# Graph attention over 212,500 edges: 29 of 1661 gathers move from GpSimd to the queues of SyncE and ScalarE

## The chip, the cores and the metric

The kernel runs on one core of one Trainium2 chip. The metric is the device time of one execution in microseconds. The core has TensorE (PE, matmuls; its weight loads are listed as PEld), VectorE (DVE), ScalarE (ACT), GpSimd (POOL) and SyncE (SP); ACT, POOL and SP also issue DMA transfers, and all transfers run on the core's 16 DMA engines.

## The reference, cut to what matters

One layer of a graph network, all float32, for 12,500 nodes of 256 features. Layer norm; then a graph attention with 8 heads over 212,500 edges (sorted by their destination), beside a mixing block with an MLP; the two are added; then a layer of 8 experts. The part around the change is the attention:

```python
h = jnp.einsum('ni,hif->hnf', x, W)
s_src = jnp.einsum('hnf,hf->hn', h, a_src)
s_dst = jnp.einsum('hnf,hf->hn', h, a_dst)
ea = (s_src[:, src] + s_dst[:, dst]).T
ea = jnp.where(ea > 0, ea, NEG_SLOPE * ea)
m = jax.ops.segment_max(ea, dst, num_segments=num_nodes)
ea = jnp.exp(ea - m[dst])
s = jax.ops.segment_sum(ea, dst, num_segments=num_nodes)
ea = ea / (s[dst] + EPS)
wf = hn[src] * ea[:, :, None]
out = jax.ops.segment_sum(wf, dst, num_segments=num_nodes)
```

`hn[src]` is a gather: every edge needs the row of its source node.

## The kernel before, in words

**Stages.** Three stages with a barrier between them. The node stage writes a table in DRAM: one row of 272 numbers (1088 bytes) for a node, 256 features and 16 scores. The edge stage works through the edges. The expert stage comes last.

**Edge stage.** The edges are cut into 1661 chunks of 128; 16 chunks make a group, and there are 104 groups. The rows of a group go into one of three buffers, `rows` (128 edges by 16 chunks by 272 numbers). All gathers are POOL's, in order (`edges_pool`, L1220): one indirect DMA for a chunk, 128 rows of the table, whose numbers stand in a column of `srcix`. Before a chunk of group k, POOL waits until the matmuls of the same chunk of group k - 3 have read the buffer (the count `sum`). When all rows of a group are there, ACT copies their 16 scores out (`copy_scores`, L1318), PE turns them (L1266, L1267), DVE masks, scans and subtracts maxima (`edge_scores`), ACT takes the exponential (`exp_scores`, L1324), PE turns it back (L1273), ACT copies the weights (`copy_weights`, L1329), DVE multiplies the rows by them (`weigh`, L1430), and PE sums the rows of equal destinations by a matmul with a 0/1 matrix (`sums`, L1284, two matmul records for a chunk). Three PSUM banks take the sums in turn, and ACT copies each out (`copy_sums`, L1338). At the end of a group ACT issues two transfers of the sums (L1363, L1365) and the score copy of a later group.

**What sets the order.** Each engine has its program written out by hand, group after group: `edges_pool`, `edges_tensor`, `edges_vector`, `edges_scalar`, `edges_sync`. In four places of each group a step of other work is taken, `beside()`: first the moments of the mixing block, then its MLP for supertiles of 512 nodes (13 steps each), then from group 92 on the merging of sums that cross a chunk's border. `beside()` takes the same number of steps on every engine, so the engines stay in step by it.

**SP's queue** in the edge stage: the edges' node numbers for a group two ahead (`edge_ids`, L1230, two transfers), which wait until DVE has read the older numbers; one number loaded from SBUF into a register and a branch on it (L1243; a rare case with transfers of its own), and a count `far` that ACT's `copy_sums` waits for two groups later (L1253); and in the steps beside, the MLP's transfers: `m_xt` (L1003) waits for PE, `xm_d` (L1008) waits for DVE, and `m_xs` (L1020) follows. In the expert stage SP loads numbers into registers and issues transfers at addresses worked out from them (`fetch`, L2151, L2157, L2160); L2151 and L2160 read DRAM.

Of the kernel before, what the change touches and what calls it, by code (L numbers as in the profile page):

```python
# [7 lines left out]
F32 = mybir.dt.float32  # L8
I32 = mybir.dt.int32
BF16 = mybir.dt.bfloat16  # L10
# [4 lines left out]
P = 128  # L15
# [8 lines left out]
KD = D // P  # L24
TILES = -(-N_NODES // P)
N_PAD = TILES * P
ST = 4
SUPERS = [(s, min(ST, TILES - s)) for s in range(0, TILES, ST)]
NS = len(SUPERS)
GH, GF = 8, 32  # L30
ROW = D + 2 * GH
CB = 16
GROUPS = -(-N_EDGES // (P * CB))
BLOCKS = -(-GROUPS * CB // P)
CHUNKS = BLOCKS * P
REAL = -(-N_EDGES // P)
# [17 lines left out]
NR = 3  # L54
# [76 lines left out]
class Sems:  # L131
    def __init__(self, nc):
# [9 lines left out]

        self.a_w, self.a_x, self.a_xt, self.a_h = new("a_weights_in"), several("a_x_in", NXB), several("a_xt_in", NXB), several("a_h_out", NXB)
        self.wcat, self.a_zero = new("wcat_ready"), new("frag_zeroed")
# [121 lines left out]
class Bufs:  # L266


    def __init__(self, nc, a, out):
        self.a, self.out = a, out  # L270
        dram = lambda name, shape: nc.dram_tensor(name, shape, F32, kind="Internal").ap()
# [19 lines left out]
        self.norm = A("norm", [P, 2, TILES], F32)  # L291
        self.far, self.anyfar, self.islast = A("far", [1, CHUNKS], I32), A("anyfar", [1, GROUPS], I32), A("islast", [P, CHUNKS], BF16)
        mark = nc.sbuf_base
# [39 lines left out]
        self.sdm, self.d1, self.d2, self.ea, self.fm = (A(f"g_{n}", [P, P], F32) for n in ("sdm", "d1", "d2", "ea", "fm"))  # L333
        self.wgt = A("g_w", [P, P], F32)
        mark_mlp = nc.sbuf_base

# [10 lines left out]
        self.m_hn, self.m_xs = (A(n, [P, ST, D], F32) for n in ("m_hn", "m_xs"))  # L347
        self.m_hnt, self.m_hid, self.m_st = A("m_hnt", [P, KD, ST * P], F32), A("m_hid", [P, MT, ST * P], F32), A("m_st", [P, ST, 16], F32)

# [861 lines left out]


def edges_pool(p, S, B, groups):
    for k in groups:
        b = k % NR
        for j in range(min(CB, REAL - k * CB)):
            col = k * CB + j
            if k >= NR:
                p.wait_ge(S.sum, (k - NR) * CB + j + 1)
            p.indirect_dma_start(out=B.rows[b][:, j, :], out_offset=None, in_=B.table[:, :],  # L1220
                                 in_offset=bass.IndirectOffsetOnAxis(ap=B.srcix[:, col:col + 1], axis=0)).then_inc(S.rows_in[b], 16)


# [8 lines left out]

def edges_sync(sp, S, B):
    beside = Beside(mix_sync(sp, S, B), mlp_sync(sp, S, B), merge_sync(sp, S, B))
    for k in range(GROUPS):
        if NR <= k + 2 < GROUPS:
            edge_ids(sp, S, B, k + 2)
        for _ in range(3):
            beside()

        b = k % 2
        sums = 16 * CB * (k // 2)
        is_wide = sp.value_load(B.anyfar[0:1, k:k + 1], min_val=0, max_val=1)  # L1243
        with sp.If(is_wide > 0):
            sp.wait_ge(S.a_zero, 32)
            sp.wait_ge(S.ev, CB * (k + 1))
            for j in range(CB):
                at = sp.value_load(B.far[0:1, k * CB + j:k * CB + j + 1], min_val=FAR + NEAR, max_val=NOT_WIDE)
                sp.dma_start(B.frag[bass.ds(at, P - NEAR), :], B.fout[b][NEAR:P, j, :], cond=at < NOT_WIDE,
                             bounds_check="skip_entire_dma").then_inc(S.far[b], 16)  # L1250
                sp.wait_ge(S.far[b], sums + 16 * (j + 1))
        with sp.Else():
            sp.sem_inc(S.far[b], 16 * CB)  # L1253
        beside()
    for _ in beside.steps:
        pass
# [54 lines left out]
def edges_scalar(a, S, B):  # L1311
    beside = Beside(mix_scalar(a, S, B), mlp_scalar(a, S, B), merge_scalar(a, S, B))

    def copy_scores(k):
        r, b = k % NR, k % 2
        a.wait_ge(S.rows_in[r], 16 * (CB * (k // NR) + min(CB, REAL - k * CB)))
        a.wait_ge(S.tsc, max(k - 1, 0))
        a.activation(B.sc_e[b][:, :, :].rearrange("p j (c h) -> p j c h", h=GH),  # L1318
                     B.rows[r][:, :, D:ROW].rearrange("p c (j h) -> p j c h", h=GH), ACT.Copy).then_inc(S.sce, 1)
# [22 lines left out]
    copy_weights(0)  # L1342
    copy_scores(1)
    for k in range(GROUPS):
        more, early = k + 1 < GROUPS, k + 2 < GROUPS
        copy_sums(k, 0)
        beside()
        copy_sums(k, 1)
        if early:
            exp_scores(k + 1)  # L1350
        beside()
        if early:
            copy_weights(k + 1)
        elif more:
            copy_scores(k + 1)
        copy_sums(k, 2)
        beside()
        copy_sums(k, 3)
# [7 lines left out]
        if k + 3 < GROUPS:  # L1366
            copy_scores(k + 2)
        beside()
    for _ in beside.steps:
# [986 lines left out]
def sync_program(sp, S, B):  # L2356
    nodes_sync(sp, S, B)
    barrier(sp, S, 1)
    for k in range(NR):
        edge_ids(sp, S, B, k)  # L2360
    edges_sync(sp, S, B)
    barrier(sp, S, 2)
    late(route_sync(sp, S, B), experts_sync(sp, S, B))
    for q in range(NF):
        sp.wait_ge(S.e_x1[q], max(stored_to(r) for r in range(q, len(ROUNDS), NF)))
    for u in range(NOUT):
        sp.wait_ge(S.x_y[u], 32 * len(range(u, SLOTS, NOUT)))
# [38 lines left out]
```

## Time and profile before

| | |
|---|---|
| median of 3 runs | 3269.79 us (3268.51 to 3273.8) |
| the profiled execution | 3275.46 us |
| its span in the profile | 3274.2 us |
| busy: PE, PEld | 2662.3 us (81%), 2075.5 us (63%) |
| busy: DVE, ACT, POOL | 2014.8 us (62%), 1551.8 us (47%), 2246.2 us (69%) |
| granted clock of PE, mean of the span | 0.916 |

Busy time is a share of the whole span, over stages with different limits. An engine's idle time is put down to what ended it: an engine and its line, a DMA, or "issue" where the profile shows nothing that it waited for. The issuing of a transfer is listed on a queue (SPq, ACTq, POOLq) and is not counted as busy, nor are loads of registers. The time of an issue is not the time of the transfer; "landing" is that from the issue to the arrival.

### The profile page before, as it was taken

To read this page: it belongs to the slowest core of one execution; us is meant where nothing else is said; L and a number is where in the kernel's file an instruction comes from. 1 tells how busy PE (TensorE), PEld (TensorE's weight loads), DVE (VectorE), ACT (ScalarE), POOL (GpSimd) and SP (SyncE) were. 2 spreads that over 40 slices of the span, in tenths; PEclk is the share of its full clock that TensorE was granted. 3 is DMA by queue.
4 is the path that set the end of the run, shared out by engine and by line. 5 is a ranking of instruction groups with operands and counts; after the bars stand their busy time and mean duration, and the time that the engine had idled before them with its cause. 6 is when DMAs were issued, how large, how long until landed. Compare 5 with 4: busy or idle time off the path is not lost.

```text
span 3274.2 us, 42149 instructions
## 1 busy us (share of the span) xinstructions
PE 2662.3 (81%) x11566; PEld 2075.5 (63%) x11566; DVE 2014.8 (62%) x5421; ACT 1551.8 (47%) x3381; POOL 2246.2 (69%) x2200
## 2 busy tenths in 40 slices
PE   8657776888888888988889886656289998899998
PEld 6545555565665666656666565444168886778887
DVE  7445567676776766767767676776655564453222
ACT  5335543544555555555555554333155444444443
POOL 0277777777777777777777777774677776776445
PEclk9879988999999999999999998777589999999999
DMA  8797766566665666666656666554877676666553
GB/s 276 241 297 205 197 179 167 161 173 178 170 183 163 169 184 173 169 173 172 179 162 176 175 164 174 161 162 111 288 193 165 158 160 150 138 134 147 95 88 56
DMA packets 399208, 561.97 MB, mean 172 GB/s; under 512 B 72714, under 2 KB 319520, under 8 KB 398795
## 3 DMA queue, kind: packets, MB, share of 16 engines
q0 software_dynamic: 124704, 298.62, 35.6%
q1 hardware_dynamic: 197033, 171.49, 18.4%
q10 hardware_dynamic: 77161, 88.52, 10.4%
q8 instruction: 99, 1.62, 0.2%
q14 instruction: 211, 1.72, 0.2%
HBM read 403.25 MB, written 170.61 MB: 175 GB/s over the span
## 4 chain that ended last, share of the span: by engine, by line
PE 55%; POOL 13%; DMA 12%; issue 8%; ACT 7%; DVE 4%; ACTq 0%; SPq 0%; POOLq 0%; DVEq 0%
PE bank L1284 21%; DMA rows<-table,srcix 9%; PE bank L1083 7%; PE bank L2198 6%; PE bank L2185 6%; POOL rows L1220 5%; PE bank L1072 5%; POOL out L2274 3%; POOL sorted_d L1724 3%; PE bank L1045 2%; DMA out<-x_y,x_dest 2%; PE bank L853 1%; PE bank L593 1%; PE bank L594 1%; ACT L1324 1%
## 5 line engine op out<-in xcount | busy, mean ns | idle before, releaser
L1220 POOL DMA_INDIRECT rows<-table,srcix x1661 | 1597.5, 962 | 506.0 <-issue 347.0
L1284 PE MATMUL bank<-rows,onehot 128*128 128x272 f32 x3328 | 929.8, 427 | 56.0 <-ACT fout L1338 50.8
L1338 ACT ACTIVATE fout<-bank 128x272 f32<-128x272 f32 x1664 | 640.2, 397 | 574.6 <-PE bank L1284 529.1
L1284 PEld LDWEIGHTS bank<-rows,onehot 128*128 128x128 f32 x3328 | 668.5, 208 | 242.8 <-ACT fout L1338 76.7
L1430 DVE TENSOR_TENSOR rows<-rows,bank 128x1024 f32<-128x1024 f32 x416 | 484.1, 1213 | 173.5 <-ACT rows L1329 173.2
L2274 POOL DMA_INDIRECT out<-x_y,x_dest x210 | 338.6, 1613 | 247.4 <-DMA out<-x_y,x_dest 185.3
L2185 PE MATMUL bank<-x_int,x_w1c 128*128 128x256 f32 x1680 | 388.0, 385 | 24.2 <-issue 21.9
L2198 PE MATMUL bank<-e_w,x_ht 128*128 x1680 | 386.9, 384 | 5.8 <-issue 2.9
L2185 PEld LDWEIGHTS bank<-x_int,x_w1c 128*128 128x128 f32 x1680 | 322.7, 193 | 72.7 <-issue 28.3
L2223 ACT ACTIVATE x_ht<-bank,x_b1c 128x256 f32<-128x256 f32 x420 | 173.9, 470 | 369.1 <-PE bank L2185 369.0
L2198 PEld LDWEIGHTS bank<-e_w,x_ht 128*128 128x128 f32 x1680 | 315.0, 192 | 49.6 <-issue 9.9
L1072 PE MATMUL bank<-m_hnt,fc_w 128*128 128x512 f32 (+1 forms) x600 | 287.8, 604 | 23.9 <-ACT m_hid L1188 23.8
L1083 PE MATMUL bank<-fc_w,m_hid 128*128 128x256 f32 x1176 | 268.2, 379 | 0.0
L1266 PE MATMUL bank<-ident,sc_e 128*128 128x128 f32 x104 | 38.8, 373 | 277.3 <-ACT sc_e L1318 267.9
L1403 DVE SCALAR_TENSOR_TENSOR g_sdm<-notself,bank 128x128 f32<-128x128 f32 x104 | 29.9, 288 | 360.9 <-PE bank L1267 360.0
L1318 ACT ACTIVATE sc_e<-rows 128x256 f32<-128x256 f32 x104 | 43.3, 416 | 430.6 <-DMA rows<-table,srcix 410.4
L1083 PEld LDWEIGHTS bank<-fc_w,m_hid 128*128 128x128 f32 x1176 | 223.5, 190 | 32.8
L1724 POOL DMA_INDIRECT sorted_d<-e_hn,e_row x196 | 193.3, 986 | 65.0 <-issue 58.8
L1395 DVE TENSOR_TENSOR onehot<-bank,loc 128x2032 f32<-128x2032 f32 x104 | 235.7, 2266 | 0.2
L1266 PEld LDWEIGHTS bank<-ident,sc_e 128*128 128x128 f32 x104 | 16.6, 159 | 317.5 <-ACT sc_e L1318 306.4
L2251 DVE TENSOR_TENSOR x_y<-bank,x_b2c 128x512 f32<-128x512 f32 x105 | 72.3, 689 | 213.3 <-PE bank L2198 213.3
L1072 PEld LDWEIGHTS bank<-m_hnt,fc_w 128*128 128x128 f32 x600 | 119.2, 200 | 120.6 <-issue 75.9
(376 smaller groups left out, 3250.2 us busy)
## 6 DMA issues: line engine op xcount, KB each, us to landing
frag<-fout ACTq DMA_DIRECT2D x104, 544.0 KB
x_in<-sorted_d SPq DMA_DIRECT2D x105, 260.0 KB, 3.2
rows<-table,srcix POOLq DMA_INDIRECT x1661
x_b2c<-in_L_ffn_b SPq DMA_DIRECT2D x105, 128.0 KB, 3.8
frag<-in_x ACTq DMA_DIRECT2D x1, 13416.0 KB
table<-hr SPq DMA_DIRECT2D x24, 544.0 KB, 4.0
xs<-in_x SPq DMA_DIRECT2D x24, 512.0 KB, 6.1
xg<-in_x SPq DMA_DIRECT2D x24, 512.0 KB, 6.3
```

The source lines that it names most:

```text
L1072: t = pe.matmul(bank[own[m % 2]][:, 0:n * P], B.mw1[:, kk, m * P:(m + 1) * P], B.m_hnt[:, kk, 0:n * P], start=(kk == 0), stop=(kk == KD - 1))
L1083: t = pe.matmul(bank[own[i // 2]][:, i % 2 * D:(i % 2 + 1) * D], B.m_hid[:, m, i * P:(i + 1) * P], B.mw2[:, m, :], start=(m == 0), stop=(m ...
L1220: p.indirect_dma_start(out=B.rows[b][:, j, :], out_offset=None, in_=B.table[:, :], in_offset=bass.IndirectOffsetOnAxis(ap=B.srcix[:, col:c ...
L1284: pe.matmul(B.banks[2 + c % 3][:, 0:ROW], B.onehot[k % 2][:, j, :], B.rows[k % NR][:, j, :], start=True, stop=True).then_inc(S.sum, 1)
L1338: a.activation(B.fout[k % 2][:, j, :], B.banks[2 + c % 3][:, 0:ROW], ACT.Copy).then_inc(S.ev, 1)
L1395: v.tensor_tensor(B.onehot[b][:, :, 0:P - 1], B.banks[0][:, 2 * P:3 * P - 1].unsqueeze(1).to_broadcast([P, CB, P - 1]), B.loc[:, k * CB:(k ...
L1430: v.tensor_tensor(h, h, w.unsqueeze(3).to_broadcast([P, n, GH, GF]), ALU.mult).then_inc(S.wgh, 1)
L1724: p.indirect_dma_start(out=B.sorted_d[:, :], out_offset=bass.IndirectOffsetOnAxis(ap=B.e_row[:, j, at:at + 1], axis=0), in_=B.e_hn[r % NH] ...
L2185: t = pe.matmul(out, B.w1c[u][:, k, m * P:(m + 1) * P], B.gt[u][:, k, :], start=(k == 0), stop=(k == KD - 1))
L2198: t = pe.matmul(bk[BANKS_OUT[u]][:, i * D:(i + 1) * D], B.ht[u][:, m, i * P:(i + 1) * P], B.w2[:, bass.ds(ex * HT + m, 1), :], start=(m == ...
L2223: a.activation(B.ht[u][:, m, :], B.banks[BANKS_H[m * 2 // HT]][:, m % 2 * ET:(m % 2 + 1) * ET], ACT.Gelu, bias=B.b1c[w][:, m:m + 1]).then_ ...
L2274: p.indirect_dma_start(out=B.out[:, :], out_offset=bass.IndirectOffsetOnAxis(ap=B.dest[j % (NOUT + 1)][:, i:i + 1], axis=0), in_=B.y[j % N ...
```

## The change

Of the 104 groups, 20 (6, 11, ... 101) have their last chunk, and 9 (12, 23, ... 100) their last chunk but one, gathered by another queue than POOL's: the 20 by SP, the 9 by ACT. The node numbers of these 29 chunks are loaded into SBUF by three transfers at the start of the edge stage. In its steps SP loads eight of a chunk's numbers at a time into registers and issues eight transfers of one row, from the table into a side buffer of 128 rows (one for each of the two queues); it issues 7 rows in each of its four steps of a group. ACT does the same with 3 rows in each of five places between its copies. When all 128 rows are in, one transfer copies the side buffer into the chunk's place in `rows`; the next chunk's first row waits until that copy has landed. ACT's score copy waits for the copy as well as for the gathers that POOL still does. Semaphores of the node stage are used again for the new counts, the numbers share the memory of `far`, and a tile of statistics, `m_st`, becomes narrower to make room for the side buffers.

```diff
+SIDE_LOAD, SIDE_EVERY, SIDE_STEP = 8, (5, 11), (7, 3)
+SIDE = [list(range(every + 1, GROUPS - 2, every)) for every in SIDE_EVERY]
+SIDE_ENGINE = (mybir.EngineType.SP, mybir.EngineType.Activation)
...
-        self.far, self.anyfar, self.islast = A("far", [1, CHUNKS], I32), A("anyfar", [1, GROUPS], I32), A("islast", [P, CHUNKS], BF16)
+        self.far_ids, self.anyfar, self.islast = A("far_and_side_ids", [P, CHUNKS], I32), A("anyfar", [1, GROUPS], I32), A("islast", [P, CHUNKS], BF16)
+        self.far = self.far_ids[0:1, :]
...
+        self.side = several("side_rows", 2, [P, ROW])
...
+def pooled(k):
+
+    return [j for j in range(min(CB, REAL - k * CB)) if not any(k in SIDE[w] and j == CB - 1 - w for w in range(2))]
+
+
+def pooled_to(k):
+
+    return sum(16 * len(pooled(g)) for g in range(k % NR, k + 1, NR))
+
+
 def edges_pool(p, S, B, groups):
     for k in groups:
         b = k % NR
-        for j in range(min(CB, REAL - k * CB)):
+        for j in pooled(k):
             col = k * CB + j
             if k >= NR:
                 p.wait_ge(S.sum, (k - NR) * CB + j + 1)
@@ -1221,6 +1238,59 @@
                                  in_offset=bass.IndirectOffsetOnAxis(ap=B.srcix[:, col:col + 1], axis=0)).then_inc(S.rows_in[b], 16)
 
...
+def load_side_ids(sp, S, B):
+    for w, i in ((0, 0), (0, SIDE_BLOCK), (1, 0)):
+        n = min(len(SIDE[w]) - i, SIDE_BLOCK)
+        first = (SIDE[w][i] * CB + CB - 1 - w) * P
+        ids = B.far_ids[32 * (1 + i // SIDE_BLOCK + 2 * w):32 * (1 + i // SIDE_BLOCK + 2 * w) + 1, 0:n * P]
+        sp.dma_start(ids.rearrange("o (n e) -> o n e", e=P),
+                     bass.AP(B.src.tensor, first, [[P, 1], [SIDE_EVERY[w] * CB * P, n], [1, P]])).then_inc(S.side_id, 16)
+
+
+def side_rows(e, S, B, w, i):
+    if i < len(SIDE[w]):
+        e.wait_ge(S.side_out[w], side_out_to(w, i))
+        e.wait_ge(S.side_id, SIDE_IDS)
+        for p in range(0, P, SIDE_LOAD):
+            _, nodes = B.nc.values_load_multi_w_load_instructions(
+                side_ids(B, w, i)[:, p:p + SIDE_LOAD], engines=[SIDE_ENGINE[w]], min_val=0, max_val=N_PAD - 1,
+                skip_runtime_bounds_check_because="a node of the graph")
+            for j, node in enumerate(nodes, p):
+                e.dma_start(B.side[w][j:j + 1, :], B.table[bass.ds(node, 1), :]).then_inc(S.side_in[w][i % len(S.side_in[w])], 16)
+                if j % SIDE_STEP[w] == SIDE_STEP[w] - 1:
+                    yield
+
+
+def side_chunk(e, S, B, w, k):
+    i = SIDE[w].index(k)
+    e.wait_ge(S.side_in[w][i % len(S.side_in[w])], side_in_to(w, i))
+    e.wait_ge(S.sum, (k - NR + 1) * CB)
+    e.dma_start(B.rows[k % NR][:, CB - 1 - w, :], B.side[w][:, :]).then_inc(S.side_out[w], 16)
+
...
 def edges_sync(sp, S, B):
+    side = side_rows(sp, S, B, 0, 0)
     beside = Beside(mix_sync(sp, S, B), mlp_sync(sp, S, B), merge_sync(sp, S, B))
     for k in range(GROUPS):
         if NR <= k + 2 < GROUPS:
             edge_ids(sp, S, B, k + 2)
+        if k + 1 in SIDE[0]:
+            for _ in side:
+                pass
+            side_chunk(sp, S, B, 0, k + 1)
+            side = side_rows(sp, S, B, 0, SIDE[0].index(k + 1) + 1)
         for _ in range(3):
             beside()
+            next(side, None)
 
         b = k % 2
         sums = 16 * CB * (k // 2)
@@ -1252,6 +1329,7 @@
         with sp.Else():
             sp.sem_inc(S.far[b], 16 * CB)
         beside()
+        next(side, None)
     for _ in beside.steps:
         pass
...
     def copy_scores(k):
         r, b = k % NR, k % 2
-        a.wait_ge(S.rows_in[r], 16 * (CB * (k // NR) + min(CB, REAL - k * CB)))
+        a.wait_ge(S.rows_in[r], pooled_to(k))
+        for w in range(2):
+            if k in SIDE[w]:
+                a.wait_ge(S.side_out[w], side_out_to(w, SIDE[w].index(k) + 1))
         a.wait_ge(S.tsc, max(k - 1, 0))
...
+    side = side_rows(a, S, B, 1, 0)
     for k in range(GROUPS):
         more, early = k + 1 < GROUPS, k + 2 < GROUPS
+        if k + 2 in SIDE[1]:
+            for _ in side:
+                pass
+            side_chunk(a, S, B, 1, k + 2)
+            side = side_rows(a, S, B, 1, SIDE[1].index(k + 2) + 1)
         copy_sums(k, 0)
+        next(side, None)
         beside()
         copy_sums(k, 1)
         if early:
             exp_scores(k + 1)
+        next(side, None)
         beside()
         if early:
             copy_weights(k + 1)
         elif more:
             copy_scores(k + 1)
         copy_sums(k, 2)
+        next(side, None)
         beside()
         copy_sums(k, 3)
...
         if k + 3 < GROUPS:
             copy_scores(k + 2)
+        next(side, None)
         beside()
...
     for k in range(NR):
         edge_ids(sp, S, B, k)
+    load_side_ids(sp, S, B)
     edges_sync(sp, S, B)
     barrier(sp, S, 2)
```

## Rows read from the trace of the kernel before

**Rows 1.** The page, costliest groups: busy us, mean ns of one, idle before.

```profile
L1220 POOL DMA_INDIRECT rows<-table,srcix x1661 | 1597.5, 962 | 506.0 <-issue 347.0
```

**Rows 2.** The view of line L1220: ns min/median/max, first and last start.

```profile
L1220 POOL DMA_INDIRECT rows<-table,srcix x1661: 942/946/1948, 153.3 to 2255.5; - x185
```

**Rows 3.** Windows: length; busy of L1220, then of PE, PEld, DVE, ACT, POOL; clock, DMA.

```profile
153.30:2256.50 2103.20, 1597.47 (x1661) 0.91 0.64 179
...
600.00:1800.00 1200.00, 1043.63 (x4125) 764.42 (x4125) 866.83 (x1983) 630.25 (x1377) 910.84 (x950) 0.95 0.62 173
```

**Rows 4.** Waits of POOL: us in total, times, longest us.

```profile
POOL rows L1220 <- issue: 347.0, 1139, 0.3
...
POOL rows L1220 <- PE bank L1284: 159.0, 522, 0.3
```

**Rows 5.** Waits of ACT, 600 to 1800 us: us in total, times, longest us.

```profile
ACT fout L1338 <- PE bank L1284: 319.0, 275, 5.3
ACT sc_e L1318 <- DMA rows<-table,srcix: 161.0, 40, 8.0
...
ACT fout L1338 <- SPq L1253: 2.7, 4, 1.9
```

**Rows 6.** Windows from 150 us: gathers of L1220 (POOL), then matmuls of L1284 (PE).

```profile
150.00:1000.00 850.00, 642.31 (x672) 0.90 0.68 191
...
150.00:1800.00 1650.00, 1249.49 (x1305) 0.93 0.65 182
...
150.00:1000.00 850.00, 352.42 (x1264) 250.99 (x1264) 0.90 0.68 191
...
150.00:1800.00 1650.00, 698.86 (x2544) 499.86 (x2544) 0.93 0.65 182
```

**Rows 7.** Timeline of SP's queue in the expert stage: start us, us, issue.

```profile
2701.34 0.35 SPq L2160 DMA_DIRECT2D x_b2c<-in_L_ffn_b  x1
2707.67 0.37 SPq L2151 DMA_DIRECT2D x_in<-sorted_d  x1
2708.81 0.50 SPq L2157 DMA_DIRECT2D x_b1c<-x_b  x1
2709.51 0.46 SPq L2160 DMA_DIRECT2D x_b2c<-in_L_ffn_b  x1
```

**Rows 8.** Timeline of SP's queue in the edge stage.

```profile
1038.93 0.59 SPq L1230 DMA_DIRECT2D dsr<-in_dst  x1
1039.57 0.59 SPq L1230 DMA_DIRECT2D dsr<-in_src  x1
```

**Rows 9.** The page, DMA issues: KB each, median us from issue to landing.

```profile
x_in<-sorted_d SPq DMA_DIRECT2D x105, 260.0 KB, 3.2
```

**Rows 10.** Waits of SP, 153 to 2290 us: us in total, times, longest us.

```profile
SPq L1003 <- PE bank L1045: 648.2, 24, 37.8
SPq L1008 <- DVE m_x L1141: 556.2, 25, 47.5
SPq L809 <- PE bank L853: 213.6, 22, 41.8
SPq L1480 <- DVE mg_first L1642: 167.9, 3, 65.2
SPq L1230 <- DVE notself L1389: 70.7, 11, 20.3
SPq L1003 <- DVE wqa L976: 38.1, 1, 38.1
SPq L1474 <- DMA last_d<-fout: 31.3, 1, 31.3
```

**Rows 11.** Timeline of ACT and its queue, at 1044 and 2269 us.

```profile
1044.25 0.42 ACT L1318 ACTIVATE sc_e<-rows 128x256 f32<-128x256 f32 x1 [1.65 <-DMA rows<-table,srcix]
...
2269.41 0.38 ACT L1329 ACTIVATE rows<-bank 128x256 f32<-128x256 f32 x1 [0.53 <-PE bank L1274]
2269.42 0.33 ACTq L1363 DMA_DIRECT2D frag<-fout  x1
```

More of the change, by code:

```diff
@@ L141, in __init__ @@
         self.ix_hot, self.ix_hist, self.ix_sums = new("ix_hot_ready"), new("ix_histogram"), new("ix_sums")
-        self.a_w, self.a_x, self.a_xt, self.a_h = new("a_weights_in"), several("a_x_in", NXB), several("a_xt_in", NXB), several("a_h_out", NXB)
+        self.a_w, self.a_x, self.a_xt, self.a_h = new("a_weights_and_side_ids_in"), several("a_x_in", NXB), several(
+            "a_xt_in_and_side_out", NXB), several("a_h_out_and_side_rows_in", NXB)
+        self.side_id, self.side_out, self.side_in = self.a_w, self.a_xt[0:2], (self.a_h, self.a_xt[2:3])
         self.wcat, self.a_zero = new("wcat_ready"), new("frag_zeroed")
@@ L269, in __init__ @@
     def __init__(self, nc, a, out):
-        self.a, self.out = a, out
+        self.nc, self.a, self.out = nc, a, out
         dram = lambda name, shape: nc.dram_tensor(name, shape, F32, kind="Internal").ap()
@@ L347, in __init__ @@
         self.m_hn, self.m_xs = (A(n, [P, ST, D], F32) for n in ("m_hn", "m_xs"))
-        self.m_hnt, self.m_hid, self.m_st = A("m_hnt", [P, KD, ST * P], F32), A("m_hid", [P, MT, ST * P], F32), A("m_st", [P, ST, 16], F32)
+        self.m_hnt, self.m_hid, self.m_st = A("m_hnt", [P, KD, ST * P], F32), A("m_hid", [P, MT, ST * P], F32), A("m_st", [P, ST, 12], F32)
         nc.sbuf_base = mark_mlp
@@ L1221, in edges_pool, with side_out_to, side_in_to, side_ids @@
                                  in_offset=bass.IndirectOffsetOnAxis(ap=B.srcix[:, col:col + 1], axis=0)).then_inc(S.rows_in[b], 16)
+SIDE_IDS = 64 + 16 * 3
+SIDE_BLOCK = CHUNKS // P
+def side_out_to(w, i):
+    return 16 * len(range(w, len(LOADED), NXB)) + 16 * i
+def side_in_to(w, i):
+    sems = (NXB, 1)[w]
+    begun = (len(range(i % NXB, NS, NXB)), len(range(2, len(LOADED), NXB)))[w]
+    return 16 * begun + 16 * P * (i // sems + 1)
+def side_ids(B, w, i):
+    part = 32 * (1 + i // SIDE_BLOCK + 2 * w)
+    at = i % SIDE_BLOCK * P
+    return B.far_ids[part:part + 1, at:at + P]
+def load_side_ids(sp, S, B):
[22 more added lines that the diff above has]
+    e.dma_start(B.rows[k % NR][:, CB - 1 - w, :], B.side[w][:, :]).then_inc(S.side_out[w], 16)
 def edge_ids(sp, S, B, k):
```

## The prediction

> **What bounds the kernel now.** I begin with the costliest groups of the page: one gather line of GpSimd (POOL), L1220, is busy for 1597.5 us and idle for 506.0 us ahead of its instructions, more than any other group [rows 1]. The line's own view says that it runs from 153.3 to 2255.5 us [rows 2]: that is the edge stage. Busy and idle together are 2103.5 us, and the window from the first gather to the end of the last is 2103.2 us long [rows 3]. So the stage is one unbroken string of 1661 gathers, 2103.5 / 1661 = 1.266 us apart. The list of waits must tell whether anything holds POOL back: its idle time is 1139 gaps "issue" and 522 gaps "PE", and the longest of either is 0.3 us [rows 4]. A gap of 0.3 us that is the same after both is POOL's own pause, and not a wait for a free buffer of rows. Compare TensorE (PE): between 600 and 1800 us it is busy for 1043.6 of 1200 us [rows 3]; a high share, but ScalarE (ACT) waits there 161.0 us for rows that a gather brings [rows 5].
>
> How far POOL is ahead comes from counting. A chunk's buffer is free again when its two matmuls of L1284 are done. By 1000 us there are 672 gathers and 1264 / 2 = 632 chunks summed: 40 of 48 buffers taken, 8 in hand; by 1800 it is 1305 against 1272, 15 in hand [rows 6]. So POOL can go faster by 10 us (8 x 1.266) before a buffer stops it, and from then on the rest must keep up at the new pace.
>
> **What the change removes.** 29 gathers leave POOL: 29 x 1.266 = 36.7 us of an unbroken string, all on the path. The pace falls from 2103.5 / 104 = 20.23 to (2103.5 - 36.7) / 104 = 19.87 us for one group. Next in line is the loop of PE, ACT and VectorE (DVE). In 600 to 1800 us, 59.3 groups, ACT waits 161.0 us for rows, 2.7 us in a group [rows 5], and must give up only 0.36 of them. PE has (1200 - 1043.6) / 59.3 = 2.6 us idle in a group. So this loop can follow. The bytes are the same, only in smaller pieces, and the DMA engines are at a share of 0.62 [rows 3]. I cost the 29 further copies from buffer to buffer, of 136 KB each, at nothing on the transfer side.
>
> **What it adds on SP.** Each of 20 chunks costs SP 128 row transfers, 16 loads of eight numbers, one copy and two waits for landings. No row of before shows a transfer of one row of the table. The nearest is an issue of SP at an address from a register: 0.35 us (L2160, one row of DRAM), with 0.20 us between the end of the issue ahead and its start (2709.31 to 2709.51) [rows 7]. That gap holds the address and a wait. Two issues with neither are 0.05 us apart (L1230) [rows 8]. A row has the address and no wait, so I take 0.15 + 0.35 = 0.50 us; bounds 0.40 (0.05 and 0.35) and 0.66 (0.20 and the 0.46 of the slower issue). A load: from the end of L2151 to the start of L2157 it is 0.77 us (2708.04 to 2708.81), of which 0.20 is the address and wait again: 0.57 us for a number [rows 7]. A load of eight lies between this 0.57 and 8 x 0.57 = 4.6; I take 0.57, because it is one step that asks for eight neighbouring words. A landing takes 3.2 us from the issue (x_in, the nearest gather-like row) [rows 9]; two per chunk, of which the rows' one is partly past when SP comes to it. Sum for a chunk: 64 + 9.1 + 0.4 + 3.2 to 6.4 = 77 to 80 us. Bounds: 51 + 9.1 + 0.4 = 61 and 84 + 73 + 7 = 164 us.
>
> Is there room? From 153 to 2290 us SP waits 648.2 + 556.2 + 213.6 + 167.9 + 70.7 + 38.1 + 31.3 = 1726 us [rows 10]; the other 411 us are its own work, 20 us in five groups. Five groups at the new pace last 99.4 us, so a chunk may take **79 us**. My sum lies just on it. SP gives up nearly all its idle time and hence its lead. Queued behind its rows are the numbers of the next group (L1230), the loads and stores of the MLP (L1003, L1008, L1020), the `far` counts for which ACT has already waited four times [rows 5], and the copy of the side rows, for which ACT's score copy now waits. SP comes to an iteration some 5 us ahead of the score copy in the tightest places (1038.93 against 1044.25) [rows 8, 11]; a step of 7 rows takes 4 us of that. Such a copy comes late by a few us, once in five groups, and 5 x 2.7 us of ACT's slack and the buffers in hand take it.
>
> The Trainium skill ("DMA: Bandwidth & Descriptors", Rules for kernel authors and Anatomy of one DMA) says to coalesce many small transfers, as one under 64 KB pays mostly overhead, and gives about 2.0 us fixed for each. Paid in turn that would be an estimated 256 us for a chunk, and SP would be far too slow. The trace speaks against paying it in turn: SP issues its next transfer 0.64 us after the one ahead [rows 8], while a landing takes 3.2 us.
>
> **What it adds on ACT.** Nine chunks, 15 rows in a group while one is under way (43 steps of 3, in 8.6 of 11 groups): 15 x 0.50 + 1.9 x 0.57 = 8.6 us of issuing in a group. ACT is idle for (1200 - 630.3) / 59.3 = 9.6 us in a group [rows 3], and its queue issues while the engine computes (an issue at 2269.42 inside the activation from 2269.41) [rows 11]. So the rows mostly hide behind the copies that are already queued. They show where the queue has just waited itself: behind the score copy, and between the exponential and the weights' copy; 3 x 0.50 to 2.1 us (with a load) at each, against 2.7 us of slack and another 319.0 / 59.3 = 5.4 us of waits for PE's sums [rows 5]. Nine waits for its own copy: 3.2 us less the 1.7 us of four copies that run meanwhile, 1.5 us; 19 of 59 groups have no wait for rows to cover it, so 9 x 1.5 x 19/59 = 4 us. A gain on ACT is excluded, since nothing leaves it.
>
> Loading the numbers (three transfers, once) lies in the 20 us (16 x 1.266) in which the first group is gathered and costs nothing; the narrower statistics tile costs nothing either. Uncovered, the three issues would cost 2 us.
>
> **Sum.** The profiled execution takes 3275.5 us, 5.7 above the median of 3269.8. Against it: 3275.5 - 36.7 + 4 = 3242.8. Against the median, for which I forecast: 3237; with some 3 us for late copies, **3240 us**.
>
> **The rivals.**
> A, POOL stays the bound: the sum, 3240, own range 3229 to 3262 (the full 36.7 with 4 us of spread below; four fifths of it lost above). For it: the unbroken string. Chance 0.56.
> B, SP becomes the bound, and it is slower. Place: SP's rows and loads between two copies. From 79 us a chunk every us more costs 20 us, and at 79 + 36.7/20 = 81 us the gain is gone. With rows at 0.55 us and a load of eight at twice one load it is 70.4 + 18.2 + 0.4 + 6.4 = 95 us, 16 over, and the time 3240 + 320 = 3560; with 84 us it is 3340. For it: my sum has no room. Against it: rows and loads need no check and no wait, which the rows that I priced them by have. Chance 0.22. The Trainium skill ("Runtime: NRT & Kernel Launch", Instruction fetch mechanics) gives about 200 ns for each register that a load fills, also in bulk. By it eight take 1.4 us more than one, an estimated 22 us for a chunk, and the time would be some 3680; no row here shows a load of several numbers.
> C, ACT's rows stretch the loop: 2 x 2.1 us exposed in 78% of the groups is 3.3 us on average, 0.6 over the 2.7 of slack; 104 x 0.6 = 62, so 3300. For it: PE waits for ACT already. Against: it has 5.4 us more of waits for sums. Chance 0.12.
> D, the relief is not used: POOL gains its 8 to 15 buffers and then waits for sums, as late copies take what it saved; 3270. Against: ACT waits for rows in 40 of 59 groups. Chance 0.10.
>
> **How the numbers follow.** About 0.2% is what a measurement of this kernel can tell from no change. A is faster, B and C slower, D the same: 0.56, 0.10, 0.34. The range runs from 3229 to 3345: it takes A, C, D and the mild part of B; what is left out, loads or rows much dearer than one shown, is under 2 in 10.
>
> **What would show it.** Right: 1632 gathers still 1.27 us apart with no gap over 0.3, ending near 2220; SP's waits nearly gone; rows 0.5 us apart on SP. Wrong: POOL gaps of several us released by PE (a buffer not free), score copies that wait for the copied side rows, SP issuing without a pause and ACT waiting for `far` counts (B), or weight copies late behind ACT's issues (C).

## The result and the profile after

The changed kernel takes 3347.93 us (median of 8 runs, 3336.09 to 3359.37) against 3274.79 us for the kernel before (8 runs, 3268.51 to 3279.19): the ratio is 1.0224 [1.0206, 1.0242]. The forecast was 3240, and the time lies above the range too. The profiled execution took 3352.25 us, and its span of 3351.0 us is 77 us longer than before. The granted clock of PE over the whole span is that of before (0.919 against 0.916); single stretches differ, as the first groups will show.

First the gathers, which answer to [rows 1], among the page's costliest groups of the changed kernel, with the matmuls that sum the rows:

```profile
L1237 POOL DMA_INDIRECT rows<-table,srcix x1632 | 1574.4, 965 | 598.1 <-issue 341.4
L1362 PE MATMUL bank<-rows,onehot 128*128 128x272 f32 x3328 | 934.0, 420 | 266.2 <-ACT fout L1419 256.9
```

The view of the gather line (duration in ns, first and last start), as [rows 2]:

```profile
L1237 POOL DMA_INDIRECT rows<-table,srcix x1632: 941/949/1941, 154.0 to 2325.3; - x182
```

And POOL's waits from 153 to 2365 us (us in total, times, longest), as [rows 4]:

```profile
POOL rows L1237 <- issue: 341.4, 1119, 0.3
POOL rows L1237 <- PE bank L1362: 256.8, 513, 7.5
```

29 gathers are gone, yet the last one starts 69.8 us later (2325.3 against 2255.5). The gap behind PE is no longer the same 0.3 us each time: the longest is 7.5 us. At the old 0.305 us each (159.0 / 522), 513 gaps would be 156 us; they are 256.8. So the string did lose its 36.7 us, and POOL then stood for 100 us before buffers that had not come free; with 3 ns more for each gather (5 us) that makes up the 70. The remaining 7 us of the span come after the last gather.

Who was late? ACT's waits in the same stretch, shortened:

```profile
ACT m_hid L1195 <- issue: 111.2, 63, 5.3
...
ACT sc_e L1399 <- DMA rows<-table,srcix: 70.3, 4, 46.1
...
ACT m_hnt L1189 <- issue: 48.3, 25, 5.2
ACT L1195 <- issue: 47.1, 37, 3.8
ACT sc_e L1399 <- DMA rows<-side_rows: 44.7, 11, 10.6
ACT xg L837 <- issue: 41.0, 25, 8.8
```

The waits "issue" of L1195, L1189 and L837 are new. ACT there stands behind its own queue: 111.2 + 48.3 + 47.1 + 41.0 = 248 us. Its waits for gathered rows are nearly gone (4 times, one of them the 46 us of the first group), so it is ACT's loop that sets the pace now, and POOL waits for it. The sums line shows the next link: PE waits 256.9 us for ACT to empty the sums (`fout`). The kernel before, in PE's waits from 153 to 2365 us:

```profile
PE bank L1266 <- ACT sc_e L1318: 267.9, 64, 16.3
PE bank L1284 <- ACT fout L1338: 50.8, 53, 1.4
```

There PE stood for the score copies; in the changed kernel it stands for these only 68.3 us. So what stood between POOL and PE has moved: it was the rows, now it is ACT's copies.

One group in the timeline of ACT and its queue (start, us, what; in brackets the idle time before it):

```profile
795.07 0.36 ACTq L1453 DMA_DIRECT2D frag<-fout  x1
795.46 0.35 ACTq L1455 DMA_DIRECT2D last_d<-fout  x1
795.92 0.42 ACT L1399 ACTIVATE sc_e<-rows 128x256 f32<-128x256 f32 x1 [0.88 <-ACT fout L1419]
796.06 2.81 ACTq L1282 DMA_DIRECT2D side_rows<-table  x3
798.97 1.09 ACT L1189 ACTIVATE m_hnt<-bank 128x512 f32<-128x512 f32 x2 [2.63 <-issue]
799.94 0.98 ACT L1419 ACTIVATE fout<-bank 128x272 f32<-128x272 f32 x3
```

The three rows start while the score copy runs, but they take 2.81 us with a load of numbers among them, and the copy covers 0.28 us of that. All behind them on ACT start 2.6 us late, the four copies of sums too, for which PE stands 1.6 us in this group.

SP, finally. Its waits from 153 to 2290 us, as [rows 10], the four longest:

```profile
SPq L1010 <- PE bank L1052: 80.3, 18, 10.7
SPq L816 <- PE bank L860: 72.9, 15, 27.1
SPq L1278 <- DMA rows<-side_rows: 40.7, 14, 5.7
SPq L1015 <- DVE m_x L1148: 27.6, 11, 5.3
```

They add up to 247 us with the short ones, of 1726 before. SP has hardly any lead left, as foretold, but its rows are not what most of the time goes to: in the page's chain that ended last SP's issues of L1282 hold 3%, ACT's 8%.

### The profile page after: what moved, and what is told of

Read it like the earlier page. It is cut to its first block, busy times and chain, and to the rows that moved or that the text cites. A ratio compares the mean times of both kernels' runs of the same rounds, so it can differ in the third digit from the quotient of the medians.

```text
span 3351.0 us, 53813 instructions
## 1 busy us (share of the span) xinstructions
PE 2713.7 (81%) x11566; PEld 2077.0 (62%) x11566; DVE 2016.6 (60%) x5421; ACT 1530.3 (46%) x3381; POOL 2223.4 (66%) x2171
## 3 DMA queue, kind: packets, MB, share of 16 engines
q10 hardware_dynamic: 80761, 91.03, 10.4%
## 4 chain that ended last, share of the span: by engine, by line
PE 49%; ACTq 11%; issue 10%; ACT 8%; POOL 7%; DMA 6%; SPq 5%; DVE 4%; POOLq 0%; DVEq 0%
PE bank L1362 16%; ACTq L1282 8%; PE bank L2289 7%; PE bank L2276 7%; PE bank L1090 6%; PE bank L1079 4%; ACT fout L1419 3%; POOL sorted_d L1815 3%; SPq L1282 3%; POOL out L2365 3%; PE bank L860 2%; DMA rows<-side_rows 2%; PE bank L600 1%; DMA out<-x_y,x_dest 1%; PE bank L601 1%
## 5 line engine op out<-in xcount | busy, mean ns | idle before, releaser
L1237 POOL DMA_INDIRECT rows<-table,srcix x1632 | 1574.4, 965 | 598.1 <-issue 341.4
L1362 PE MATMUL bank<-rows,onehot 128*128 128x272 f32 x3328 | 934.0, 420 | 266.2 <-ACT fout L1419 256.9
L1362 PEld LDWEIGHTS bank<-rows,onehot 128*128 128x128 f32 x3328 | 633.6, 201 | 492.9 <-ACT fout L1419 343.8
L1419 ACT ACTIVATE fout<-bank 128x272 f32<-128x272 f32 x1664 | 612.1, 398 | 587.7 <-PE bank L1362 531.1
L1079 PE MATMUL bank<-m_hnt,fc_w 128*128 128x512 f32 (+1 forms) x600 | 298.2, 623 | 31.9 <-ACT m_hid L1195 31.9
L1195 ACT ACTIVATE m_hid<-bank,fc_b 128x512 f32<-128x512 f32 (+1 forms) x150 | 100.2, 678 | 146.1 <-issue 111.2
L1808 POOL DMA_INDIRECT e_fr<-frag,nodeix x98 | 99.3, 1013 | 29.7 <-issue 29.4
```

The source lines that it names most:

```text
L1079: t = pe.matmul(bank[own[m % 2]][:, 0:n * P], B.mw1[:, kk, m * P:(m + 1) * P], B.m_hnt[:, kk, 0:n * P], start=(kk == 0), stop=(kk == KD - 1))
L1362: pe.matmul(B.banks[2 + c % 3][:, 0:ROW], B.onehot[k % 2][:, j, :], B.rows[k % NR][:, j, :], start=True, stop=True).then_inc(S.sum, 1)
L1419: a.activation(B.fout[k % 2][:, j, :], B.banks[2 + c % 3][:, 0:ROW], ACT.Copy).then_inc(S.ev, 1)
```

## The experiments

Each is run against the kernel before on the same chip. Where an engine's chunks are left out, so are its lines of numbers and its part of `SIDE_IDS`; the diffs leave that away, and some also the line that empties its list. The median of before was 3267.86 us beside the first four runs below; 3269.86 beside SP's 14 and 16, 14 with ACT's 9, and the rows ahead of the copies of sums; 3267.52 beside SP's 25, six rows ahead of the score copy, 3 chunks one row in a place, and the first run from fixed places; 3269.26 beside SP's 16 with 3, the run meant to keep the loads, the last 7, and the change from fixed places; 3270.24 beside the last two that divide loads and registers.

**Which engine's chunks?** SP's 20 alone:

```
+SIDE[1] = []
```

> SP's 20 chunks stay on SP, ACT's 9 go back to POOL (1641 gathers). Theory ACT: ACT's row issues hold its copies up, because its queue does not pass an activation that still waits; without them this is faster than the kernel before, by up to 20 x 1.266 = 25 us, some 3250 to 3265. Theory SP: SP's late copies of the side rows are the loss; then this is about as slow as the changed kernel, 3330 to 3350.

3257.16 us, 0.9953 [0.9937, 0.9968]: faster, but by 10.7 of the 20 x 1.266 = 25.3 us. ACT's 9 alone:

```
+SIDE[0] = []
```

> ACT's 9 chunks stay on ACT, SP's 20 go back to POOL (1652 gathers). Theory ACT: slower than the kernel before, 3310 to 3345, almost the whole loss of the change with SP's relief missing. Theory SP: about 3265 to 3275, the relief of 11 us or no difference.

3300.38 us, 1.0091 [1.0076, 1.0107]: ACT's part loses by itself, though less than the 3310 expected at least. Against its relief of 9 x 1.266 = 11.4 us stands a price of 44 us. Neither, only the list of numbers and the narrower tile:

```
+SIDE = [[], []]
```

> No chunk leaves POOL; the side buffers, the shared semaphores and the narrower statistics tile stay. Both theories: as before, within 0.2%. A difference would be that of the places in memory alone.

3269.44 us, 1.0003 [0.9992, 1.0014]: that part costs nothing. Then ACT's rows as an extra, with all 1661 gathers left on POOL. The copied rows go to an unused place and no score copy waits for them:

```
-    return [j for j in range(min(CB, REAL - k * CB)) if not any(k in SIDE[w] and j == CB - 1 - w for w in range(2))]
+    return list(range(min(CB, REAL - k * CB)))
...
-    e.dma_start(B.rows[k % NR][:, CB - 1 - w, :], B.side[w][:, :]).then_inc(S.side_out[w], 16)
+    e.dma_start(B.spare[i, :, :], B.side[w][:, :]).then_inc(S.side_out[w], 16)
...
-        for w in range(2):
-            if k in SIDE[w]:
-                a.wait_ge(S.side_out[w], side_out_to(w, SIDE[w].index(k) + 1))
```

> POOL gathers all 1661 chunks; ACT issues the rows of its 9 chunks all the same, into its side buffer and from there to an unused place in DRAM, and no score copy waits for them. Theory ACT: the issuing alone costs it, so 3310 to 3350, as the kernel with ACT's chunks only or up to 11 us more. Theory that the wait for the copied rows costs it: 3270 to 3280.

3299.87 us, 1.0086 [1.0066, 1.0106], the same as with the 9 chunks in use. So the loss is the work on ACT's queue, loads and issues together, and not a wait for copied rows. And relieving POOL of 9 gathers was worth nothing beside it: the loop was the bound in both.

**How much can SP take?** 14, 16 and 25 chunks; the diff is that for 14, the tuples of the other two are (6, 11), (6, 3) and (4, 11), (9, 3):

```
-SIDE_LOAD, SIDE_EVERY, SIDE_STEP = 8, (5, 11), (7, 3)
+SIDE_LOAD, SIDE_EVERY, SIDE_STEP = 8, (7, 11), (5, 3)
+SIDE[1] = []
```

> SP alone gathers 14 chunks (every 7th group, 5 rows in a step), POOL 1647. Theory that SP's queue is full with 20 chunks and its copies come late: with 14 SP has room for its rows, the score copies do not wait for side rows, and the full relief of 14 x 1.266 = 18 us shows, 3248 to 3254, more than the 20 chunks gave. Theory that a chunk on SP gives 0.55 us (11 of 20) whatever the load: 3260.

> SP alone gathers 16 chunks (every 6th group, 6 rows in a step), POOL 1645. Full queue theory: between the two, near the full relief of 20 us, 3246 to 3258. Constant gain for a chunk: 3259.

> SP alone gathers 25 chunks (every 4th group, 9 rows in a step), POOL 1636. SP's waits fell by some 1500 us with 20 chunks, 76 us a chunk; 25 need 1900 and SP's own 411 beside, against a stage of 2140. If SP's queue is then the bound: 3400 to 3450. If a full queue only makes the copies late: 3250 to 3275.

14 chunks give 3250.04 us (0.9936 [0.9923, 0.9948]), 16 give 3247.48 (0.9928 [0.9916, 0.9941]), 25 give 3528.39 (1.0806 [1.0791, 1.0821]). The first two gain 19.8 and 22.4 us, all of 14 and 16 x 1.266 = 17.7 and 20.3; 16 on SP alone is faster than both kernels. 25 chunks cost more than the 3400 to 3450 us expected. There the score copies wait for SP, as ACT's waits from 153 to 2600 us show:

```profile
ACT sc_e L1400 <- DMA rows<-side_rows: 505.8, 25, 30.7
```

and SP itself waits for next to nothing (153 to 2290 us):

```profile
SPq L1279 <- DMA rows<-side_rows: 32.2, 22, 2.8
SPq L1011 <- PE bank L1053: 10.0, 6, 2.9
```

The first of these rows with 20 on SP alone:

```profile
ACT sc_e L1400 <- DMA rows<-side_rows: 161.7, 19, 13.7
```

With 16 it is 8.6 us, twice. So at 20 nearly every copy comes late, by 8.5 us on average. Not every late copy costs as much. With 20 chunks the score copy of group 100 starts 13.6 us earlier than before (16.6 with 16 chunks). That of group 101 waits 11.5 us for the last copied rows, and the last score copy of all is 10 us early, where with 16 chunks it is 20. So in these traces most of what 20 chunks lose against 16 is lost at the last copy, with two groups left behind it to catch up. A full SP also brings one transfer of the MLP late (`fc_b`, issued at 533 us, for which PE stands 14.0 us, and not at all with 16 or before); by group 24 that has been made up.

**SP's 14 beside ACT's 9**, the diff above without its last line:

> As the changed kernel, but SP gathers 14 chunks and not 20; ACT's 9 stay. Theory that the two losses add up beyond their sum because SP with 20 chunks has no lead left to take ACT's delays: 3275 to 3300, no worse than ACT's chunks alone. Theory that any rows on both queues at once cost more (they share what issues them, or both use up the slack of the same loop): 3310 to 3340.

3305.47 us, 1.0105 [1.009, 1.012], just above the one expected range and below the other. SP's relief of 19.8 us is gone as soon as ACT's rows are there; and 20 chunks in place of 14 cost another 38 us (73.1 over their kernel before, against 35.6).

**Where on ACT's queue?** Rows ahead of the copies of sums (four places, four rows in each), then six rows in one place ahead of the score copy (4 chunks):

```
-        copy_sums(k, 0)
         next(side, None)
+        copy_sums(k, 0)
...
```

> ACT alone gathers its 9 chunks, but issues 4 rows ahead of each of the four copies of sums, after the MLP's activation, and not 3 right behind them. Theory that the queue stops at an activation that waits, so that rows behind the copies hold up the next activation: rows ahead of the copies lie in the wait for PE's sums (5.4 us in a group), so 3265 to 3285. Theory that ACT's issuing costs the same wherever it stands: about 3300.

```
+        next(side, None)
         if k + 3 < GROUPS:
             copy_scores(k + 2)
-        next(side, None)
```

> ACT alone gathers 4 chunks (every 22nd group), 6 rows in one place of a group, ahead of the score copy, where ACT waits for POOL's rows anyway (2.7 to 3.9 us in a group). If rows cost nothing inside that wait: 3260 to 3270 (relief 5 us). If every row on ACT costs its share wherever it stands: 4 x 4.6 - 5 = 13 us slower, 3283.

Each run missed both of its expected times: 3346.36 us (1.0232 [1.021, 1.0255]) and 3548.12 us (1.0865 [1.0837, 1.0892]). I had taken ACT's wait for sums and its wait for rows as free time. The second run's timeline shows why they aren't:

```profile
1000.16 5.19 ACTq L1283 DMA_DIRECT2D side_rows<-table  x6
1005.46 0.42 ACT L1400 ACTIVATE sc_e<-rows 128x256 f32<-128x256 f32 x1 [6.22 <-issue]
```

The score copy's waits "issue" are 499.2 us in 87 groups, 5.7 each, of which about 0.9 are there without rows as well. The whole grew by 280 us, 3.2 for each of these 87 groups. So of some 4.8 us put in front of the score copy the loop took about 1.6 without growing, where [rows 5] gave 2.7 of slack. It is a rough estimate, as the granted clock is lower too (0.889 against 0.913).

**How few are free?** One row in a place, 3 chunks:

```
+SIDE_LOAD, SIDE_EVERY, SIDE_STEP = 8, (5, 26), (7, 1)
+SIDE[0] = []
```

> ACT alone gathers 3 chunks (every 26th group), 1 row in each place, 5 in a group in place of 15. If the loop has slack that takes a small delay and the loss comes from what exceeds it: no loss, 3262 to 3272 (relief 4 us). If every row on ACT costs its share of the 41 us that nine chunks cost: 3 x 4.6 - 4 = 10 us slower, 3280.

3266.83 us, 0.9999 [0.999, 1.0008]: no loss, and no gain of 3.8 us that could be told either. Beside SP's 16:

> 16 chunks on SP and 3 on ScalarE, one row in a place. If rows one by one on ScalarE are free and POOL's string is still the bound: 3247.5 less 3.8 is 3244. If the relief of POOL is used up with 16 chunks, or ScalarE's rows just pay for themselves as in the run of 3 alone: 3247.

3247.49 us, 0.993 [0.9913, 0.9948], the time of SP's 16 alone. A gain of 3.8 us, 0.12%, lies within this interval, so the run shows no gain from rows on ACT and excludes none of that size.

**What in the issuing costs?** The 9 chunks from fixed places of the table, without loads and registers:

```
-            _, nodes = B.nc.values_load_multi_w_load_instructions(
-                side_ids(B, w, i)[:, p:p + SIDE_LOAD], engines=[SIDE_ENGINE[w]], min_val=0, max_val=N_PAD - 1,
-                skip_runtime_bounds_check_because="a node of the graph")
-            for j, node in enumerate(nodes, p):
-                e.dma_start(B.side[w][j:j + 1, :], B.table[bass.ds(node, 1), :]).then_inc(S.side_in[w][i % len(S.side_in[w])], 16)
+            for j in range(p, p + SIDE_LOAD):
+                e.dma_start(B.side[w][j:j + 1, :], B.table[j:j + 1, :]).then_inc(S.side_in[w][i % len(S.side_in[w])], 16)
```

> ACT alone with its 9 chunks, without the loads of numbers and the addresses from registers: the rows come from fixed places of the table, so the edges of these 9 chunks get the wrong nodes; everything else as in the kernel with ACT's chunks only (3300). If the issues are the cost: 3285 to 3300. If the loads of eight (118 of some 600 us on the queue) and the issue right behind one are what hurts: 3262 to 3275.

3260.61 us, 0.9977 [0.9967, 0.9987]. 1152 issues on ACT's queue are still there, and 6.9 of POOL's 11.4 us of relief now show. Where the rows come from is not what differs: ACT waits for the landing of its own rows once, 9.6 us here and 9.4 with the whole 9 chunks. The next run was meant to keep the loads; its edit is the row's fixed place alone:

> ScalarE's 9 chunks alone, the loads of the nodes' numbers kept, but each row taken from a fixed place of the table, so that no row waits for a register's arithmetic; the edges of these chunks get the rows of other nodes. If the loads of eight numbers are what stretches the loop: about 3300, as with ScalarE's chunks whole (3300.4). If the rows' addresses out of registers do it: about 3261, as without loads and registers (3260.6). If only the sum of what stands in the queue counts: between the two, 3270 to 3290.

3258.22 us, 0.9968 [0.9949, 0.9986], but it separates nothing: as no row used the numbers, the view of the load's line has nothing left but a wait for a semaphore.

```profile
L1279 ACTq EVENT_SEMAPHORE  x9: 17/17/17, 206.7 to 1955.0; - x9
```

It repeats the run before it. The last two runs divide the two properly: all 144 loads with one row of eight from a register, and one load a chunk with every row from a register.

```
+                e.dma_start(B.side[w][j:j + 1, :], B.table[bass.ds(node, 1) if j == p else slice(j, j + 1), :]).then_inc(S.side_in[w][i % len(S.side_in[w])], 16)
```

> ScalarE's 9 chunks alone. All 144 loads of eight numbers are kept, but of each eight rows only the first takes its place from a register; the other seven come from fixed places of the table (the edges of these chunks get the rows of other nodes). In the run meant to keep the loads (e13) no row used their numbers and the trace has no load left, so it only repeated the run from fixed places (3258 to 3261). If the loads are what stretches ScalarE's loop: 3290 to 3300. If the arithmetic on registers ahead of each row does it: 3262 to 3268, an eighth of it being left.

```
-            _, nodes = B.nc.values_load_multi_w_load_instructions(
+            if p == 0:
+              _, nodes = B.nc.values_load_multi_w_load_instructions(
...
```

> The other way round: one load of eight numbers a chunk (9 in place of 144), and all 1152 rows take their place from a register, each of the eight used 16 times (the edges of these chunks get the rows of eight nodes). If the loads stretch the loop: 3258 to 3265. If the arithmetic on registers does: 3290 to 3300. If each is a part: both this run and the one with all the loads stand between 3265 and 3290.

3274.98 us (1.0017 [1.0005, 1.0028]) and 3269.2 us (0.9998 [0.9988, 1.0008]). The views of their lines, first that with all the loads:

```profile
L1279 ACTq TENSOR_LOAD <-far_and_side_ids x144: 712/824/1819, 207.8 to 2167.2; - x144
```

then that with one load a chunk:

```profile
L1280 ACTq TENSOR_LOAD <-far_and_side_ids x9: 711/720/760, 205.1 to 1958.5; - x9
```

```profile
L1284 ACTq MOVE side_rows<-table x1152: 29/29/41, 206.0 to 2172.7; - x192
...
L1284 ACTq FUSED_REGOPS  x72: 37/37/43, 205.9 to 1967.9; - x72
```

Against the two runs from fixed places (6.9 and 11.0 us faster than before), all the loads cost 12 to 16 us and the rows' registers 6 to 10, though the second run did its address arithmetic once for a register (72 times) and not once for a row. Together they cost 39 to 44. So neither alone is the cause, and the costs of the parts, 18 to 26 us, don't reach the whole. The waits nearly do. The table has ACT's waits "issue" before `xg`, `m_hnt` and both groups of the line of `m_hid`, from 153 to 2365 us, and what the 9 chunks cost, the change of time plus the 11.4 us of relief:

| 9 chunks on ACT | waits "issue", us | cost, us |
|---|---|---|
| from fixed places, two runs | 139.5 and 134.2 | 4.5 and 0.4 |
| one load a chunk | 168.0 | 10.4 |
| all the loads | 206.5 | 16.1 |
| whole | 247.7 | 43.9 |

Against the mean of the first two the loads add 70 us of waits and the registers 31, together 101 of the 111 that the whole adds. The time grows faster than the waits: the last 41 us of waits go with 28 us of time. A loop that takes part of the delay before it grows fits that; no run shows that it is the reason.

**Where in the stage?** The last 7 of the 9, first rows from the 23rd group on:

```
+SIDE[1] = SIDE[1][2:]
...
-    side = side_rows(a, S, B, 1, 0)
+    side = iter(())
...
+        if k == SIDE[1][0] - 12:
+            side = side_rows(a, S, B, 1, 0)
```

> ScalarE's chunks alone, but only the last 7 of the 9: the first rows are fetched from the 23rd group on, when the norms and the projection beside the first 14 groups are done. If the loss sits where ScalarE has that other work (some 45 of the us were gone by group 14): about 3262 (8.9 us of relief), up to 3270. If it comes with each group that has rows, wherever it lies: 7 of 9 of the loss, about 3293.

3277.57 us, 1.0035 [1.0022, 1.0047], between the two: a price of 8.3 + 8.9 = 17 us for 7 chunks, so 2.5 a chunk where all nine cost 4.9 each. How far the sums come by 450 us shows the early part of it (window, length, busy and count of the sums' matmuls, the same of their weights, clock, DMA share, GB/s). The kernel before:

```profile
150.00:450.00 300.00, 118.23 (x408) 83.04 (x408) 0.86 0.79 228
```

ACT's 9 alone:

```profile
150.00:450.00 300.00, 92.35 (x329) 62.16 (x330) 0.76 0.72 209
```

ACT's last 7:

```profile
150.00:450.00 300.00, 116.36 (x409) 81.38 (x410) 0.86 0.79 229
```

The changed kernel:

```profile
150.00:450.00 300.00, 95.97 (x336) 64.83 (x336) 0.77 0.74 212
```

With rows on ACT from the start, PE is 79 matmuls behind by 450 us: 79 / 32 = 2.5 groups, some 50 us. These are the groups beside which ACT also normalizes `xg`, and POOL has made 210 gathers where it had made 236. Afterwards the loop only keeps up: 865 matmuls from 450 to 1000 us against 856, 1264 from 1000 to 1800 against 1280. From fixed places it is 368 by 450 us and then 896: it catches up, and POOL has hardly stood (165.7 us behind PE in all, against 201.9). The starts of the score copies in the timelines show the same; in us later than before (417, 661 and 2263 us; a minus is earlier), groups counted from 0:

| chunks on SP, ACT | group 12 | group 24 | last group |
|---|---|---|---|
| none, 9 | 53 | 47 | 44 |
| none, 9 from fixed places | 23 | 13 | 4 |
| 14, 9 | 41 | 34 | 42 |
| 20, 9 (the change) | 46 | 50 | 80 |
| 20, none | 7 | 0 | -10 |
| 16, none | 1 | -1 | -20 |

The clock has a part in the early stretch. The windows above have it at 0.86 before and with the last 7, and at 0.76 and 0.77 where ACT has rows from the start, a mean of time at 2.4 and at 1.2 GHz; in them PE sums 329 and 336 chunk halves where it had summed 408. The matmuls of `xg` there, in PE's groups (busy us, mean ns): before, ACT's 9 alone, ACT's 9 from fixed places, the changed kernel:

```profile
L853 PE MATMUL bank<-xg 128*128 128x257 f32 (+1 forms) x392 | 68.4, 327 | 0.0
L861 PE MATMUL bank<-xg 128*128 128x257 f32 (+1 forms) x392 | 113.2, 471 | 0.0
L861 PE MATMUL bank<-xg 128*128 128x257 f32 (+1 forms) x392 | 101.6, 434 | 0.0
L860 PE MATMUL bank<-xg 128*128 128x257 f32 (+1 forms) x392 | 101.8, 434 | 0.0
```

In the changed kernel PE is busy for 51 us more than before (2713.7 against 2662.3), and 33 of them are these matmuls. The slower clock alone is not the loss, as the run from fixed places pays the same 33 us and ends faster than before. How much of the early 50 us it makes was not separated. What the later rows of the 7 chunks cost is less well shown: in the profiled execution, the fastest of the six, the last gather starts 6.2 us earlier than before, yet the median is 8.3 us above.

**Why do the same 9 cost more beside SP's 20?** The change whole, ACT's rows from fixed places:

> The change whole, but ScalarE's rows from fixed places without loads or registers (its chunks' edges get the rows of other nodes). If the loss beside SP's 20 chunks comes from ScalarE's stretched loop: 3250, the 3257 of SP's 20 alone less some 7. If SP's 20 late copies cost their 42 us beside any rows on ScalarE: 3280 to 3300.

3269.73 us, 0.9997 [0.998, 1.0014]: neither 3250 nor 3280. Loads and registers on ACT make up 73 of the 84 us by which the whole change is behind SP's 20 alone; the other 11 come with the bare issues. From 450 to 1000 us the changed kernel sums 838 chunk halves, this one 875, SP's 14 beside ACT's 9 reach 872. So it takes both, a full SP and the loads and registers on ACT, to lose the last 38 us. They come after the first groups: from group 24 to the last the changed kernel falls back by another 30 us, SP's 14 beside ACT's 9 by 8. By which link the one makes the other worse was not settled. The queues don't slow each other's issues: a row takes 0.227 us on SP and 0.235 on ACT in the change, 0.228 and 0.235 in the runs of one engine (medians). The score copies' waits for copied rows are 44.7 us (11 times) where with SP's 14 they are 22.3 (4 times), which is 22 of the 38 us if each counts in full.

The runs side by side, with POOL's waits behind PE (us in all, longest) and the start of its last gather, each from the same views as above; the medians stand against those of before given with each run:

| chunks on SP, ACT | us | POOL behind PE | last gather |
|---|---|---|---|
| none (before) | 3269.79 | 159.0, 0.3 | 2255.5 |
| 16, none | 3247.48 | 150.0, 0.3 | 2237.8 |
| 20, none | 3257.16 | 158.8, 7.2 | 2236.6 |
| none, 9 | 3300.38 | 201.9, 4.6 | 2292.2 |
| none, 9 from fixed places | 3260.61 | 165.7, 4.9 | 2258.5 |
| 20, 9 from fixed places | 3269.73 | 184.8, 8.9 | 2251.2 |
| 14, 9 | 3305.47 | 221.0, 6.9 | 2287.6 |
| 20, 9 (the change) | 3347.93 | 256.8, 7.5 | 2325.3 |

## Why the prediction was wrong, step by step

**POOL's string as the bound, 1.266 us a gather: right.** 14 and 16 gathers fewer gave their full price, and what ACT's rows lose shows as POOL standing behind PE. SP's 20 alone lose elsewhere: their last gather starts 18.9 us earlier than before, but the last score copy behind it only 10.

**The list of numbers and the narrower tile at nothing: right** (3269.44).

**SP's 77 to 80 us a chunk: right as a sum.** With SP's 20 alone its waits from 153 to 2290 us fell from 1726 to 213 us, 76 a chunk, or 78 with the waits for landings that are the chunk's own. With 25 the stage should last as long as SP's work, 411 + 25 x 78 = 2361 us; from 153 to the last gather at 2505.6 it is 2353. The terms within it were off and made up for each other, which is luck. The timeline of SP's queue, in the run with its 20 alone:

```profile
926.29 17.75 SPq L1283 DMA_DIRECT2D side_rows<-table  x28
948.03 2.68 SPq L1283 DMA_DIRECT2D side_rows<-table  x7
```

Seven rows without a load are (2.68 - 0.23) / 6 = 0.41 us apart, where I took 0.50. A load of eight came to more than my 0.57 (about half of which was no load, but the checks and waits of the row that I took it from), as the view of the changed kernel's load line (ns: least, median, most) shows:

```profile
L1278 SPq TENSOR_LOAD <-far_and_side_ids x320: 530/792/2842, 171.8 to 2289.0; - x160
L1278 ACTq TENSOR_LOAD <-far_and_side_ids x144: 715/827/2734, 207.2 to 2236.2; - x144
```

These medians alone make 128 x 0.41 + 16 x 0.79 = 65 us. Slow issues and slow loads bring the rest: on average over SP's 20 alone an issue takes 0.283 us and a load 0.93, so a row 0.47, and 128 x 0.47 + 16 x 0.93 = 75 us.

The Trainium skill ("Runtime: NRT & Kernel Launch", Instruction fetch mechanics) gives about 200 ns for each register that a load fills, in bulk too, an estimated 1.6 us for eight. The trace does not agree here: 0.79 us in the median for eight numbers from SBUF. The 2.0 us for a transfer that the prediction takes from the Trainium skill ("DMA: Bandwidth & Descriptors", Anatomy of one DMA) stand there for transfers that GpSimd issues; SP's rows follow each other after 0.41 us, so nothing like it was paid in turn.

**The 3 us for late copies: mis-sized.** I saw that the sum lay on the room of 79 us and still costed the result as a few us in one group of five. SP's 20 alone lost 25.3 - 10.7 = 14.6 us. Nineteen of 20 score copies waited for it, 8.5 us each, and in the trace the last of them cost most. Four chunks fewer and nothing was lost.

**"So the rows mostly hide behind the copies that are already queued", 4 us: this step failed.** The rows were put at nothing, and the 4 us are nine waits for ACT's own copies, of which the trace of the 9 alone shows none. Nine chunks on ACT cost 44 us alone, and more beside SP's 20. The 8.6 us of issuing in a group were set against 9.6 us in which ACT is idle; but ACT is idle there for the sums and rows of its own loop, and what stands in its queue delays the next copy of that loop. Rival C had the mechanism, and its size was near: it counted 3.3 us exposed in a group; the new waits "issue" of three lines are 248 us, 2.4 in each of 104 groups. What it had wrong is what they meet. It set them against a slack of 2.7 us taken from 600 to 1800 us, where the loop can take about 1.6; and the first groups, in which ACT also normalizes `xg` and PE's clock falls, lose most. Its 3300 meets the 3300.38 of ACT's chunks by themselves by chance: it set 62 us of loss against the full 36.7 of relief, and that run has 44 against 11.4.

**The relief as a term of its own: this failed with it.** Once ACT's loop is the bound, what SP takes from POOL is worth nothing: 3305.47 with SP's 14, 3300.38 without. The parts alone make -10.7 and +32.5 us, the whole +73.1.

**Rival B** put SP at the bound; that is what 25 chunks do, and 20 do in part. In the changed kernel ACT waits for the `far` counts once, 2.0 us, and for copied rows 44.7 us in all, so SP is behind a part of the loss at most. **Rival D**, a relief that late copies take back, is near what happened to 14.6 of the 25.3 us of SP's 20.

## What to carry to other kernels

Idle time of an engine inside a loop is not room for its queue: ask what the queue's next instruction feeds, and price what is put ahead of it in the stretch where the engine has most else to do. Where a sum lies exactly on the room, move less: 16 chunks on SP gave 22.4 us, 20 gave 10.7 and 25 lost 261 us. Try the halves of a change by themselves, for a relief of the bound counts only while the bound stays where it was.

## What the runs showed of the hardware

- One row of 1.1 KB at an address from a register takes 0.227 us of issuing on SP and 0.235 on ACT (medians of the line's view), and a run of them is 0.41 us apart on SP. I had bounded it by 0.40 and 0.66.
- A load of eight numbers takes 0.79 us on SP and 0.83 on ACT in the median, up to 2.8; a load of one takes 0.273 in the expert stage of the kernel before.
- Issues on ACT's queue overlap the activation ahead of them (at 796.06 us they start inside the score copy) but not the one behind: with six rows and a load (5.19 us) in front, the next activation started 0.11 us after their end.
- The granted clock of PE was lower where its loop was held up: 0.76 from 150 to 450 us with ACT's 9 chunks, 0.86 without, and the matmuls of `xg` were busy for 113.2 us and not 68.4.
